# Unread products in the prologue and a threefold broadcast of C in a Mamba and local-attention kernel

### Which function is being tuned?

```python
h = layernorm(x) * (1 + ca) + sa                  # rows of silu(c) @ wmod
x = x + ga * mamba(h)
h = layernorm(x) * (1 + cb) + sb
x = x + gb * local_transformer(h)                 # 2 layers: window attention, GEGLU

def mamba(h):                                     # 256 channels, 16 states
    u, res = split(h @ W_in)
    u = silu(conv4(u) + conv_b)
    delta_r, B, C = split(u @ W_x)                # 64, 16, 16 columns
    delta = softplus(delta_r @ W_dt + b_dt)
    for each state n:
        h_n[t] = exp(delta[t] * A[n]) * h_n[t-1] + delta[t] * B[t, n] * u[t]
    y = sum over n of h_n * C[:, n]
    return ((y + u * D) * silu(res)) @ W_out
```

### What was edited?

Every product without a reader is written to a PSUM bank that the next real user of it overwrites. Eight stand ahead of the first product, and four each in three later places of the prologue; each is 256 columns of FP32. The broadcast of C is written three times over in each state, nine times in the first. Beside this, the order of the prologue changes on PE and ACT, and each half of the gate's product (`res`) has banks of its own. The engines' loops over the states are written out as flat lists. Each table of POOL stands on its own, and all four come ahead of the wait for the second scan.

```diff
-        def res_banks(pair):
-            return psum[2:4] if pair == 0 else psum[0:2]
+        def res_banks(pair, half):
+            return psum[2 + 2 * half:4 + 2 * half] if pair == 0 else psum[0:2]
...
 # gpsimd
-                    pool.wait_ge(scan_done, g + 1)
-                    pool.wait_ge(cs_done, g + 1)
-                    if pair == 0 and n == 1:
-                        make_tables()
...
+            weigh(0, 0)
+            make_table(0, 0)
+            make_table(0, 1)
+            make_table(1, 0)
+            make_table(1, 1)
+            weigh(0, 1)
...
 # scalar, prologue
             act.preload_act_table_set("silu_and_others")
-            act.wait_ge(s_w, ALL_W)
-            for h in range(2):
-                head_tap(0, h)
-            for h in range(2):
-                head_gate(0, h)
-            for h in range(2):
-                head_silu(0, h)
-                if h == 0:
-                    head_rank(0, 0)
+            head_tap(0, 0)
+            head_tap(0, 1)
+            head_silu(0, 0)
+            head_gate(0, 0)
+            head_silu(0, 1)
+            head_rank(0, 0)
+            head_gate(0, 1)
             head_rank(0, 1)
...
                 if f == 0:
-                    act.wait_ge(res_done[1], 2)
...
 # tensor
                 after(pe, cs_done, g)
-                pe.matmul(bC[:, :], sel[:, STATE + n, :], parts[pair][:, :], start=True,
-                          stop=True).then_inc(bcC_done, 1)
+                for _ in range(9 if g == 0 else 3):
+                    last = pe.matmul(bC[:, :], sel[:, STATE + n, :], parts[pair][:, :], start=True, stop=True)
+                last.then_inc(bcC_done, 1)
...
+            def keep_busy(bank, count):
+                for _ in range(count):
+                    pe.matmul(bank[:, 0:256], mean_w[:, :], mean_w[:, :].unsqueeze(1).broadcast_to([128, 2, 128]),
+                              start=True, stop=True)
...
+            pe.wait_ge(s_set_pool, 1)
+            keep_busy(psum[5], 8)
+            turn_cond()
             head_transpose(0, 0)
             head_center(0, 0)
             head_transpose(0, 1)
             head_var(0, 0)
             head_center(0, 1)
             mod_rows(range(0, 2), psum[3])
             head_var(0, 1)
-            for h in range(2):
-                head_u(0, h)
-            for h in range(2):
-                head_res(0, h)
-            mod_rows(range(2, 6), psum[4])
-            for h in range(2):
-                head_xdbl(0, h)
-            for h in range(2):
-                head_dt(0, h)
+            keep_busy(psum[5], 4)
+            head_u(0, 0)
+            head_u(0, 1)
+            head_res(0, 0)
+            keep_busy(psum[5], 4)
+            head_xdbl(0, 0)
+            head_res(0, 1)
+            head_xdbl(0, 1)
+            mod_rows(range(2, 6), psum[2])
+            keep_busy(psum[3], 4)
+            head_dt(0, 0)
+            head_dt(0, 1)
+            keep_busy(psum[3], 4)
+            broadcast_b(0, 0)
+            broadcast_c(0, 0)
```

More of the change, by code:

```diff
@@ L464, in tail_gate, with make_table @@
                 pool.tensor_tensor(z[:, :, :], z[:, :, :], sr[e][:, :, :], ALU.mult).then_inc(z_done, 1)
-            def make_tables():
+            def make_table(layer, c):
                 half = DH // 2
                 pool.wait_ge(s_late, ALL_LATE)
[L470 to L480, removed]
+                scale_of = qks[:, layer, c, :]
+                pool.tensor_tensor(tables[:, layer, :, 2 * c, :], rope[:, :, 2 * c, :],
+                                   scale_of.unsqueeze(1).broadcast_to([128, 2, DH]), ALU.mult)
+                for s in range(2):
+                    o = 1 - s
+                    last = pool.tensor_tensor(tables[:, layer, :, 2 * c + 1, s * half:(s + 1) * half],
+                                              rope[:, :, 2 * c + 1, s * half:(s + 1) * half],
+                                              scale_of[:, o * half:(o + 1) * half].unsqueeze(1)
+                                              .broadcast_to([128, 2, half]), ALU.mult)
                 last.then_inc(s_made, 1)
@@ L593, in _ @@
             head_keep(0)
-            for h in range(2):
[L595 to L600, removed]
+            head_delta(0, 0, 0)
+            head_delta(0, 0, 1)
+            head_delta(0, 1, 0)
+            head_delta(0, 1, 1)
+            weigh(0, 0)
[4 more added lines that the diff above has]
+            weigh(0, 1)
+            weigh(0, 2)
+            weigh(0, 3)
+            weigh(0, 4)
+            weigh(0, 5)
+            head_keep(1)
+            weigh(0, 6)
+            weigh(0, 7)
+            weigh(0, 8)
+            weigh(0, 9)
+            head_split(1, 1)
+            weigh(0, 10)
+            head_delta(1, 1, 0)
+            weigh(0, 11)
+            head_delta(1, 1, 1)
+            weigh(0, 12)
+            weigh(0, 13)
+            head_du(1, 1)
+            weigh(0, 14)
+            weigh(0, 15)
+            weigh(1, 0)
+            weigh(1, 1)
+            weigh(1, 2)
+            tail_gate(0)
+            weigh(1, 3)
+            low_part(0, wqkv_whole, wqkv, 0)
+            weigh(1, 4)
+            weigh(1, 5)
+            low_part(1, w1_whole, w1, 0)
+            weigh(1, 6)
+            weigh(1, 7)
+            low_part(2, wqkv_whole, wqkv, 1)
+            weigh(1, 8)
+            weigh(1, 9)
+            low_part(3, w1_whole, w1, 1)
+            weigh(1, 10)
+            first_sets()
+            weigh(1, 11)
+            weigh(1, 12)
+            weigh(1, 13)
+            shift_rest(0)
+            weigh(1, 14)
+            weigh(1, 15)
             shift_rest(1)
@@ L631, in _, with cond_exp, decay @@
             act.preload_act_table_set("natural_log_exp_and_others")
[L633 to L637, removed]
+            def cond_exp():
+                act.wait_ge(s_mod, 1)
+                act.activation(condT[:, :], psum[2][:, 0:BATCH], ACT.Exp, scale=-1.0).then_inc(s_set_act, 1)
+            def decay(pair, n):
                 g = pair * STATE + n
                 r = n % 2
+                if n == 0:
+                    act.wait_ge(delta_done[1], pair * 2 + 2)
+                    after(act, delta_done[0], 2 if pair == 0 else 0)
+                if g == 0:
+                    act.wait_ge(s_set_dve, SET_DVE)
                 after(act, scan_done, g - 1)
@@ L771, in high_part @@
                     act.wait_ge(s_hi, 3 + 2 * layer)
+                else:
+                    act.wait_ge(s_wqkv, 16)
+                    after(act, s_late, ALL_LATE * layer)
                 act.activation(parts_of[0][:, layer, :], whole[layer][:, :], ACT.Copy).then_inc(s_hi, 1)
[L774 to L815, removed]
-                    if pair == LAST and n == 1:
-                        high_part(w1_whole, w1, 1)
-                    if pair == LAST and n == 14:
-                        squares(0, 0, 0)
-                        squares(0, 0, 1)
@@ L931, in _ @@
+            head_tap(0, 1)
[4 more added lines that the diff above has]
+            head_gate(0, 1)
             head_rank(0, 1)
             act.preload_act_table_set("natural_log_exp_and_others")
-            act.activation(a_neg[:, :, :], a_neg[:, :, :], ACT.Exp).then_inc(s_set_act, 1)
-            for h in range(2):
-                head_softplus(0, h, range(HALVES))
-            act.wait_ge(s_set_dve, SET_DVE)
-            for pair in range(PAIRS):
-                mamba(pair)
+            decay_rates()
@@ new lines, in _ @@
+            head_softplus(0, 0, range(HALVES))
+            head_softplus(0, 1, range(HALVES))
+            decay(0, 0)
+            keep_c(0, 0)
+            decay(0, 1)
+            keep_c(0, 1)
+            head_x(1, 1)
+            decay(0, 2)
+            keep_c(0, 2)
+            head_square(1, 1)
+            decay(0, 3)
+            keep_c(0, 3)
+            head_rstd(1, 1)
+            decay(0, 4)
+            keep_c(0, 4)
+            head_modulate(1, 1)
+            decay(0, 5)
+            keep_c(0, 5)
@@ new lines, in _ @@
+            head_tap(1, 1)
+            decay(0, 6)
+            keep_c(0, 6)
+            decay(0, 7)
+            keep_c(0, 7)
+            decay(0, 8)
+            keep_c(0, 8)
+            act.preload_act_table_set("silu_and_others")
+            head_gate(1, 1)
+            head_silu(1, 1)
+            act.preload_act_table_set("natural_log_exp_and_others")
+            decay(0, 9)
+            keep_c(0, 9)
+            head_rank(1, 1)
+            decay(0, 10)
+            keep_c(0, 10)
+            head_softplus(1, 1, [0])
@@ new lines, in _ @@
+            decay(0, 11)
+            keep_c(0, 11)
+            head_softplus(1, 1, [1])
+            decay(0, 12)
+            keep_c(0, 12)
+            high_part(wqkv_whole, wqkv, 0)
+            decay(0, 13)
+            keep_c(0, 13)
+            high_part(wqkv_whole, wqkv, 1)
+            decay(0, 14)
+            keep_c(0, 14)
+            decay(0, 15)
+            keep_c(0, 15)
```

(283 more changed lines are left out.)

262 lines of the change are left out of this document (102 added, 160 removed).

### What does the profiler show before the change?

The page is one execution under the profiler, slowest core; times in us unless marked ns, Lnnn a source line. Parts: engine busy times, 40 slices in busy tenths (PEclk is TensorE's granted clock), DMA queues, the critical chain, the costliest instruction groups (busy, mean ns, idle before and its releaser), DMA issues. The chain is left out here.

```text
span 374.5 us, 5934 instructions; the slowest of 8 cores (367.1 to 374.5 us)
## 1 busy us (share of the span) xinstructions
PE 313.5 (84%) x1889; PEld 207.9 (56%) x1889; DVE 299.8 (80%) x504; ACT 258.2 (69%) x513; POOL 197.0 (53%) x237
## 2 busy tenths in 40 slices
PE   3973787797966977577978999999999999998965
PEld 2741232233522323143547788888878888886844
DVE  3547989989799999979678989979798997875712
ACT  2557575789473555531667799897979989797733
POOL 3003685587768989656854654447455443640000
PEclk9965588989696989989989999999999999999986
DMA  6780000000000000000000000000000000000000
GB/s 132 197 227 6 1 2 0 1 0 0 0 0 2 0 1 1 0 0 0 2 0 2 1 4 2 0 3 3 2 0 3 2 1 2 18 2 15 2 14 14
DMA packets 10333, 6.14 MB, mean 16 GB/s; under 512 B 4817, under 2 KB 9407, under 8 KB 10303
## 3 DMA queue, kind: packets, MB, share of 16 engines
q1 hardware_dynamic: 9863, 5.57, 5.8%
q0 software_dynamic: 144, 0.07, 0.2%
q10 hardware_dynamic: 296, 0.13, 0.2%
HBM read 5.31 MB, written 0.52 MB: 16 GB/s over the span
## 5 line engine op out<-in xcount | busy, mean ns | idle before, releaser
L506 POOL TENSOR_TENSOR hst<-hst,cs 128x1024 f32<-128x1024 f32 x32 | 75.3, 2358 | 35.8 <-DVE hst L1097 33.1
L1097 DVE TENSOR_TENSOR_SCAN hst<-dA,dbu 128x1024 f32<-128x1024 f32 x32 | 73.1, 2286 | 3.1 <-ACT dA L643 2.1
L1529 PE MATMUL bank<-hst,ident 128*128 128x512 f32 x128 | 69.7, 676 | 3.2 <-DVE z L1117 3.0
L872 ACT ACTIVATE pr<-bank,nb,rn 128x128 f32<-128x128 f32 x128 | 48.3, 468 | 3.9 <-DVE nb L1231 2.7
L1577 PE MATMUL bank<-wqkv,hT 128*128 128x512 f32 x144 | 49.1, 452 | 1.2 <-DVE rot_b L1204 1.2
L643 ACT ACTIVATE dA<-delta,a_neg 128x510 f32<-128x510 f32 x64 | 42.3, 710 | 5.6 <-DVE hst L1097 4.2
L1529 PEld LDWEIGHTS bank<-hst,ident 128*128 128x128 f32 x128 | 27.4, 217 | 31.9 <-issue 25.1
L1091 DVE TENSOR_TENSOR dbu<-du,bank 128x1024 f32<-128x1024 f32 x32 | 39.3, 1227 | 6.9 <-PE bank L1504 4.2
L557 POOL TENSOR_TENSOR rot_a<-rot_a,rot_b 128x512 f32<-128x512 f32 x32 | 40.8, 1279 | 7.4 <-DVE rot_b L1204 6.4
L648 ACT ACTIVATE cs<-bank 128x512 f32<-128x512 f32 x32 | 18.9, 591 | 36.0 <-PE bank L1507 18.7
L1504 PE MATMUL bank<-parts,sel 96*128 96x512 bf16 x32 | 14.2, 444 | 29.5 <-DVE dbu L1091 29.5
(11 more groups left out here) (183 smaller groups left out, 673.6 us busy)
## 6 DMA issues: line engine op xcount, KB each, us to landing
wqkv_whole<-in_wqkv SPq DMA_DIRECT2D x2, 768.0 KB, 6.7
w_whole<-in_w SPq DMA_DIRECT2D x2, 341.0 KB
wo<-in_wo SPq DMA_DIRECT2D x1, 512.0 KB
out<-so SPq DMA_DIRECT2D x4, 128.0 KB, 1.8
xin<-in_x SPq DMA_DIRECT2D x2, 128.0 KB, 3.4
w_in<-in_W_in SPq DMA_DIRECT2D x1, 256.0 KB, 5.6
wmod<-in_wmod SPq DMA_DIRECT2D x1, 256.0 KB, 4.4
xin<-in_x SPq DMA_DIRECT2D x1, 256.0 KB, 8.5
```

The costliest lines, as they stand in the source:

```text
L506: pool.tensor_tensor(tile, tile, cs[n % 2][:, :].unsqueeze(1).broadcast_to([128, HALVES, TOK]), ALU.mult).then_inc(hc_done, 1)
L872: last = act.activation(pr[hp][:, k, :], sc[hp][:, k * 128:(k + 1) * 128], ACT.Exp, scale=rn[e % 2][t][:, h:h + 1], bias=nb[hp][:, k:k + 1])
L1097: dve.tensor_tensor_scan(hst[n % RING][:, :, :].rearrange("p k s -> p (k s)"), dA[n % 2][:, :, :, :].rearrange("p k b s -> p (k b s)"), db ...
L1529: last = pe.matmul(yp[k][:, :], ident[:, :], hst[n % RING][:, k, :], start=(n == 0), stop=(n == STATE - 1))
```

### How long did it take before?

| what | value |
|---|---|
| median of 3 runs | 374.35 us (373.0 to 375.21) |
| the profiled execution's own time | 376.34 us |
| its span, slowest core (core 6) | 374.5 us, mean granted PE clock 0.912 |
| its fastest core (core 3) | 367.1 us, mean granted PE clock 0.932 |
| PE busy | 313.5 us (84%) |
| DVE busy | 299.8 us (80%) |
| ACT busy | 258.2 us (69%) |
| POOL busy | 197.0 us (53%) |
| granted PE clock, 20 to 30 us | 0.59 |
| granted PE clock, 50 to 56 us | 1.00 |
| granted PE clock, 90 to 110 us | 0.83 |
| granted PE clock, 200 to 350 us | 1.00 |

### What was expected?

It took handoff latencies between TensorE, ScalarE and VectorE to bound the prologue, and VectorE's product and scan the recurrence, TensorE only where late. 374.35 - 3 - 1 - 3 + 0.5 was rounded to 367.5 us, range 361.5 to 373.

### What happened to the run time?

Run time went down by 0.6%.

The changed kernel takes 372.64 us (median of 7 runs, 372.42 to 372.87), the kernel before in the same comparison 375.21 us (7 runs, 373.0 to 376.23). The ratio is 0.994, with a 95% interval of 0.9913 to 0.9968: faster by 0.6%, where 367.5 us was forecast. (The diff has four later places with four unread products each, 24 with the eight at the start; the sentence above it says three places.)

What follows compares the result with a forecast made beforehand.

Steps and rivals of the forecast that it cites:

- of that 3 us go: Recurrence: VectorE's product waits 4.2 us for TensorE's broadcast row on this core; 3 us of it go.
- 0 to 0.5 us: Recurrence: the extra rows cost two times 0.2 us in a state, on an engine with slack; 0 to 0.5 us.
- An engine with slack: Recurrence: TensorE, which carries the extra rows, has slack, so they cost only 0 to 0.5 us.
- 3 us saved: Prologue: ScalarE's wait goes and products to the first state run about twice as fast, against slower unread products; 3 us saved.
- the way to the other side: Eight fillers delay the first useful product, costing 3 us; clock still dips, 0.9 us per state there; 378 us, slower chance 0.08.
- The prediction's wait of 2.12 us: Prologue: ScalarE waits 2.12 us for the last gate product before the SiLU; the new order takes that out.
- First states, "1 us": First states: tables no longer wait for the second scan and the first reduction falls from 3.11 to 1.88 us; 1 us.

Runs made afterwards that it cites:

- the rows alone: The kernel before with only C written three times over in each state, nine times in the first; prologue and orders as before: 376.11 us, ratio 1.0029.

### Why was the prediction wrong?

The direction and the range held; the sum did not. 6.85 us were forecast and 2.6 came (375.21 to 372.64 us). (The terms as written, 3, 1 and 3 us less and 0.5 more, give 367.85 us and not 367.5.) The main cause of the outcome is not TensorE's clock but the new order of the work, in the prologue and of GpSimd's tables. With the orders alone, and not one unread product, the kernel took 371.67 us (ratio to before 0.9894, 0.9863 to 0.9924), against 372.64 us for the whole change (0.994, 0.9913 to 0.9968). The orders bring all of the gain, and the unread products take about 1 us of it back; the two intervals overlap a little, so the size of that 1 us is less sure than the gain.

- **Recurrence, "of that 3 us go": the step that failed, for most of the miss.** The prediction took 4.2 us in which VectorE's product waits for TensorE's broadcast of B, on the slowest core, and gave three quarters of it back for a faster clock. Measured over all cores, first to last scan took 129.25 us before and 129.15 after, and of the 1.07 us that state 4 gained in it none is owed to the clock. The broadcast wait did fall, to 2.1 us on the slowest core, but the scan's wait for ScalarE's decay rose from 2.1 to 4.0. Also, 4.2 us was the slowest core's wait; on the fastest core it was 0.8, and the mean of eight was 2.9, which fell to 2.2 while the wait for the decay rose from 1.9 to 3.9.
- **Extra rows, "0 to 0.5 us": mis-sized, and the place overlooked.** With C written once and all else as changed, first to last scan took 127.80 us, so the rows cost 1.35 net. "An engine with slack" is true of TensorE's sum, but in two of 32 states ScalarE, and what stands behind it, waits for exactly these rows, right after a pause in which the clock had fallen to 1.2 GHz; at that clock two more rows put off what follows them by 0.85 us. With the rows taken out in these two states only, the steps to states 9 and 31 fell from 5.38 to 4.77 and from 6.41 to 5.47 us, and first to last scan took 127.76 us: all of the loss came back. Part of the longer step to state 9 remains with every C written once (4.84 us, against 4.08 before) and is mostly gone with the orders alone (4.19). These two kernels differ in the prologue's unread products only. What differs in the profiles is the clock at state 8: where TensorE's gate products run fast (six cores before, four with the orders alone) the step takes 3.77 us on every core; where they start slow it takes 4.56 to 5.22, and with C once they start slow on all eight. So the unread products of the prologue moved a dip of the clock onto this state. This last part is read from traces, not isolated.
- **Prologue, "3 us saved": half came, and for another reason than most of the argument.** The first scan starts 1.5 us earlier. The eight products at the start let TensorE begin its work at 7.13 us instead of 4.66, and the faster products after that only make up for it: the convolution starts at 14.86 us, before at 14.46. The prediction had priced this delay, at 3 us, but as the way to the other side and not in the sum. The prediction's wait of 2.12 us, ScalarE's for the last gate product, did go (the SiLU that follows the convolution waits 0.25 us on core 4 with the orders alone), but VectorE did not get on sooner. From the convolution to the first split (VectorE's first step on the product that gives B and C) the new order takes 8.62 us in every kernel that has it, where the old took 7.84, since VectorE must finish the convolution, wait for the gate rows (2.50 us on core 4) and work through them. From there it takes 10.5 to 11.0, where the old order took 13.25, because VectorE no longer waits there. Before, the first `dt` product stood in TensorE's list behind the second half's product, whose input came late, and VectorE waited 2.65 us for it; in the new order ScalarE makes that input ahead of the second gate and of the first half's copies, and the wait is gone. The orders alone bring the first scan to 34.08 us, the eight products alone in the kernel before to 34.09, and the whole change to 34.02: each gives 1.5 us, and together they give no more.
- **The unread products in the prologue depend on each other: leaving out only the first eight is worse than leaving out all.** Without the eight at the start, the four ahead of `head_u` run at 1.2 GHz on seven of eight cores, take 3.0 to 3.6 instead of 1.9 us, and the convolution starts 1.1 us later: 374.52 us in all. Without any, nothing is lost.
- **First states, "1 us": the size was right, the cause half right.** The step to state 4 went from 5.11 to 4.04 us. It is 4.04 with the orders alone, the clock at 0.50 to 0.69 around it, and 5.11 with the rows alone. So it is the tables' place in GpSimd's list, now ahead of its wait for the second scan; behind the prologue the traces show every engine's instructions in the same order with the orders alone as before. The shorter reduction (3.11 to 1.88 us) adds nothing: on core 1 of the changed kernel it took 3.31 us, and the step is 4.04 there too.
- **The way to a slower kernel, by a late start and a clock that still dips,** half happened: with the eight products ahead the useful work began 2.5 us later, and the clock still dipped, but the orders outweighed both.

The granted clock rose from 0.917 to 0.951 in the median core of each die, and the kernel's gain does not follow it: with the orders alone it is 0.931 and 0.929 on the two dies, and the kernel is faster. That TensorE's clock follows its activity is seen throughout: 0.67 us for the centring product after the eight products, 1.19 without them, and half speed again after a wait of 2.32 us. The Trainium skill says the same (TensorE: Matmul & The Clock Gate, "What's actually happening": "the default state is throttled, and activity releases the throttle"), and the traces agree. The Trainium skill's start-to-start times for 512 columns on the same page (section "Wait — 56ns, not 53.3ns?": 426.7 ns cold, 215.7 warm) are near this case's rows too: 0.40 us between two broadcast rows at the slow clock, 0.22 at the fast one.

What stays open: why last scan to end took 207.75 us instead of 206.22 with the rows out in two states; and why the kernel before with eight unread products at its start met a clock of 0.81 instead of 1.00 on four cores. No kernel had the tables' new place or the prologue's new order alone, so the split of the gain between them (1.07 and 1.5 us) is read from the starts of the scans. Of the 1.65 us that the recurrence gained with the orders alone, 1.07 is state 4's, and 0.8 lies at states 11 and 15 (other states give 0.2 back), whose steps differ by 1.4 and 2.2 us between cores of the kernel before; that part is not explained.

### What carries over to other kernels?

Price a faster TensorE by the waits that end on it, on every core, and then look which wait comes next: here VectorE's wait only changed its name, from the broadcast to the decay. Work added to keep a clock up must stand where no engine waits for its end; a repeated write delays its reader by all its copies, and at the slow clock, which is what is found after a pause, each costs double. When a change mixes orders and fillers, run the orders alone first: four small tables started 1.3 us earlier on GpSimd were worth 1.07 us at one state, and a mean clock raised from 0.917 to 0.951 by unread products was worth nothing.

### What did the runs show of the hardware?

- After a pause of 2.32 us TensorE came back slow: it took 0.59 us for a product before it and 1.22 us for the like one after it.
- Eight products of 256 columns from rest took 5.1 to 6.8 us on different cores of the kernels that have them (0.64 to 0.84 us each, against 0.47 at the fast clock), so the moment at which the clock rises differs between cores, by an estimate from these totals by more than a microsecond.
- With the eight products ahead, the start of the useful work no longer depends on when the load of `cond` lands (4.25 to 5.36 us before), but on that moment: 6.44 to 7.80 us.
- In the kernel before with the eight products added at its start, the four cores of one die had a granted clock of 0.81 from 120 to 128 us, where three cores of the other had 1.00 and the fourth 0.97. First to last scan took 131.3 us on the first four and 129.0 on the others.
